# Sinkhorn balancing: every fourth round in the log domain, the three between as products on the last full round's exponentials

## The chip, the cores and the metric

The kernel runs on one core of a Trainium2 chip. The metric is the device time of one execution in microseconds. Before and after are timed on the same inputs.

## The reference, cut to what matters

The model has two layers over x of 8 sequences of 512 positions with 128 channels (float32). Each layer adds s * silu(g) to x: s is an attention branch, g a mixture-of-experts branch, both computed from the layer-normed x. The second layer's experts are routed by a Sinkhorn balancing of the cost of all 4096 tokens against 8 experts:

```python
def _sinkhorn(cost, n_iters=20, epsilon=0.05):
    la = cost / epsilon
    for _ in range(n_iters):
        la = la - logsumexp(la, axis=-1, keepdims=True)   # over the 8 experts
        la = la - logsumexp(la, axis=-2, keepdims=True)   # over the 4096 tokens
    return exp(la)
pi = _sinkhorn(-(xf @ gate_W.T))
_, top_idx = top_k(pi, 2)
out = sum over k of y[top_idx[:, k], token] * pi[:, k]    # y: the experts' outputs
```

The second layer's attention branch is a chunkwise delta rule (chunks of 32 positions, four heads of 32 channels): a triangular solve for each chunk, then a scan over the chunks that carries a state, beside it a short and a long filter of the values (5 and 64 taps), and a gate over the four results.

## The kernel before

The program is a row of stages, each a block of five instruction streams (TensorE, VectorE, ScalarE, GpSimd, the sync engine that issues loads) joined by a barrier: prepare, attn0, attn1, route, experts0, join0 for the first layer, and project1, `filter_and_solve`, `scan`, `gate1`, experts1 for the second. Each engine runs its own stream in the order in which it is written; waits on semaphores tie the streams together. There is no planner: the order is written out by hand.

The balancing is off the model's data path (only experts1 and the sorting before it need its result), so its 20 rounds are spread over two stages as a second thread in the streams. Class `Balance` holds them. The cost lies as [128 partitions, 32 tiles, 8 experts], 256 elements per partition. One round i of it is:

- `row_maxima` (L143 to L149, VectorE, five instructions): z = cost less the column potentials `cmb`; its maximum `rm` over the experts; z less `rm`; `zc` = cost less `rm`; `cm`, the maximum of `zc` over the tiles.
- `row_exps` (L185, ScalarE): ez = exp(z). `turn_max` (L123, TensorE): `cm` is transposed, to take its maximum over the partitions.
- `after_turn` (L151, VectorE): ez times `crec`, its sum over experts `rsum`, the reciprocal `rrec`; then the maximum of the transposed `cm` and its spread over a row, `topb`.
- `spread_max` (L127, TensorE) brings the column maxima back to all partitions; `after_spread` (L161, VectorE) copies them to `cmb` and subtracts them from `zc`; `column_exps` (L189, ScalarE): ez = exp(zc).
- `after_exps` (L166, VectorE): ez times `rrec`, and its sums over the tiles, `cpart`. `sum_columns` (L132, TensorE) adds these over the partitions with a matrix of ones.
- `after_sum` (L172, VectorE): the sums are copied from PSUM to `csum`, `crec` is their reciprocal, and the next round's `row_maxima` follows. Every fifth round (`FOLD` = 5: rounds 4, 9, 14 and 19) the sums' logarithms, which ScalarE takes in `logs` (L193), are folded into `cmb`, and `crec` is set to one.

`step` is a helper that lets VectorE wait for the instruction that it has just issued, where the next one needs its result.

In `filter_and_solve` rounds 0 to 4 run. VectorE's main work there is the triangular solve, 31 steps of a product (L2277) and a sum (L2281); 15 parts of rounds are put between its steps by the share of the solve that is done (L2271 and on). When the solve is over, the sync engine stores it (L2175), and the stage ends when the store has landed. TensorE computes the long filter, 16 groups of matmuls on bands loaded three ahead, with one of the round's three matmuls after each group (L2213).

In `scan` rounds 5 to 19 run: 5 to 7 before the first slot, then one in each slot. The loop goes over four position blocks t, and in each over q = 1 to 4 chunks and a start (q = 0 of the next t); `turn(t, q)` = 8 + 5t + q - 1 is the round of a slot, so (0,1) has round 8, (1,0) has 12, (1,4) has 16 and (2,2) has 19. A slot on TensorE is, in this order: `turn_max`; a filler (work for the next block: `turn_u`, `weights`, `values`; or an output step: `by_head`, `turn_back`); `spread_max`; `project` (L2450); `sum_columns`; `read` (L2461); `attend` (L2470); `update` (L2480); a second filler. On VectorE: `after_turn`; `advance` (L2603, the new state from the update); `after_spread` and `after_exps`; `adjust` (L2598, after project); `masked` (L2610, after attend of the slot before); `after_sum`. On ScalarE: `row_exps`, a copy of the filler's result, `column_exps`, `clear_at` (L2735, clears attend's accumulator after `masked`, and the next attend waits for it), `copy_rd`, `logs`, a copy of the second filler's result. After round 19, in (2,2), `settle` puts the final log values into z, and the sorting of the tokens takes the rounds' place in the slots. The sync queue loads the blocks, the solve's result (`c_inv`) among them, and moves the outputs out.

Of the kernel before, what the change touches and what calls it, by code (L numbers as in the profile page):

```python
# [15 lines left out]
P = 128  # L16
# [85 lines left out]
class Balance:  # L102

    FOLD = 5

    def __init__(self, nc, ctx, cost, ident):
# [6 lines left out]
        self.cm, self.cmb, self.cpart, self.csum, self.crec, self.clog = (  # L113
            sb(n, [P, NE2]) for n in ("cm", "cmb", "cpart", "csum", "crec", "clog"))
# [7 lines left out]

    def turn_max(self, pe, k_ps, i):  # L123
        pe.wait_ge(self.cm_ready, i + 1)
        self.nc.tensor.transpose(k_ps[0:NE2, 0:P], self.cm[:, :], self.ident[:, :]).then_inc(self.cmT_done, 1)

    def spread_max(self, pe, k_ps, i):  # L127
        pe.wait_ge(self.topb_ready, i + 1)
        self.nc.tensor.matmul(k_ps[:, 0:NE2], self.topb[:, :], self.ident[0:NE2, 0:NE2], start=True, stop=True)\
            .then_inc(self.cmb_done, 1)  # L130
# [20 lines left out]
    def after_turn(self, v, step, k_ps, i):  # L151
        ez = self.ez
        v.wait_ge(self.row_exp, i + 1)
        step(v.tensor_tensor(ez[:, :, :], ez[:, :, :], bc(self.crec[:, :], NT), ALU.mult))
        step(v.tensor_reduce(self.rsum[:, :], ez[:, :, :], AX.X, ALU.add))
        step(v.reciprocal(self.rrec[:, :], self.rsum[:, :]))
        v.wait_ge(self.cmT_done, i + 1)
        step(v.tensor_reduce(self.top[:, :], k_ps[0:NE2, 0:P], AX.X, ALU.max))
        v.tensor_scalar(self.topb[:, :], self.ones[0:NE2, :], self.top[:, 0:1], None, ALU.mult).then_inc(self.topb_ready, 1)

    def after_spread(self, v, step, k_ps, i):  # L161
        v.wait_ge(self.cmb_done, i + 1)
        step(v.tensor_copy(self.cmb[:, :], k_ps[:, 0:NE2]))
        v.tensor_tensor(self.zc[:, :, :], self.zc[:, :, :], bc(self.cmb[:, :], NT), ALU.subtract).then_inc(self.col_ready, 1)

    def after_exps(self, v, step, i):  # L166
        ez = self.ez
        v.wait_ge(self.col_exp, i + 1)
        step(v.tensor_tensor(ez[:, :, :], ez[:, :, :], bc(self.rrec[:, :], NE2, 2), ALU.mult))
        v.tensor_reduce(self.cpart[:, :], ez[:, :, :].rearrange("p t e -> p e t"), AX.X, ALU.add).then_inc(self.cpart_ready, 1)  # L170

    def after_sum(self, v, step, k_ps, i):  # L172
        v.wait_ge(self.csum_done, i + 1)
        step(v.tensor_copy(self.csum[:, :], k_ps[:, 0:NE2]))
# [3326 lines left out]
```

## Time and profile before

| | us |
|---|---|
| median of 3 runs | 2728.83 (2727.37 to 2734.5) |
| profiled execution | 2729.24 |
| its span, first to last instruction | 2727.4 |
| VectorE busy in the span | 1834.0 (67%) |
| TensorE busy in the span | 2026.2 (74%) |
| ScalarE busy in the span | 1178.4 (43%) |
| mean granted TensorE clock | 0.818 of full |

The time of an execution contains the span and a little before and after it. Times in rows are microseconds from the span's start. PE is TensorE, PEld its weight loads, DVE VectorE, ACT ScalarE, POOL GpSimd, SPq the sync engine's queue. Lnnn is the line of the kernel. A busy share is a mean over stages with different limits, so it is read by stage. Matmuls are pipelined, and their ends are modelled.

### The profile page before, as it was taken

The page shows a single profiled execution, that of the slowest core. Times are in us where ns is not written, and L with a number is a line of the kernel's source. Part 1 is how long each engine was busy: PE and PEld are TensorE (multiplying, and loading weights), DVE is VectorE, ACT ScalarE, POOL GpSimd, SP SyncE. Part 2 cuts the span into 40 slices and gives each one's busy share as a digit, 9 for nine tenths or more (in the row PEclk, how much of TensorE's full clock was granted, in tenths as well). Part 3 has the DMA queues.
Part 4 walks back from the last instruction along what each step waited for, and adds up shares of the span by engine and source line. Part 5 has one row for each costly group of instructions (what it writes and reads, how often), then busy time and mean ns, then how long its engine had stood idle before and what let it go on. Part 6 is the DMA issues. An engine that isn't in the chain of part 4 may idle for free. (4 is left out here: it accounts for less than half of the span.)

```text
span 2727.4 us, 45333 instructions
## 1 busy us (share of the span) xinstructions
PE 2026.2 (74%) x16029; PEld 1318.2 (48%) x16029; DVE 1834.0 (67%) x3692; ACT 1178.4 (43%) x2570; POOL 1011.7 (37%) x1227
## 2 busy tenths in 40 slices
PE   5388888799999999998778524764356647759990
PEld 3244445356665565565447423432244424448880
DVE  8788888477779779778326353989967649923333
ACT  3356666465656656656213232431123225533330
POOL 4611120365555766765613572000000017733330
PEclk8689999799999999999659755776565658769995
DMA  3311210893232140000119542344243111225543
GB/s 115 109 30 28 45 32 18 186 331 114 94 128 75 62 136 5 19 7 1 40 46 284 166 105 53 89 97 159 85 101 78 40 46 44 46 95 184 179 145 96
DMA packets 210728, 253.31 MB, mean 93 GB/s; under 512 B 81126, under 2 KB 186762, under 8 KB 208170
## 3 DMA queue, kind: packets, MB, share of 16 engines
q1 hardware_dynamic: 175818, 201.69, 25.4%
q0 software_dynamic: 15008, 34.31, 4.2%
q10 hardware_dynamic: 19680, 14.42, 1.7%
q8 instruction: 130, 2.13, 0.3%
q14 instruction: 92, 0.75, 0.1%
HBM read 193.03 MB, written 125.41 MB: 117 GB/s over the span
## 5 line engine op out<-in xcount | busy, mean ns | idle before, releaser
L1256 ACT ACTIVATE a_p<-a_s_ps,a_nmax 128x512 f32<-128x512 f32 (+3 forms) x512 | 267.7, 533 | 86.8 <-DVE a_nmax L1068 86.7
L1212 POOL TENSOR_SCALAR a_p<-a_p,a_rden 128x512 f32<-128x512 f32 (+3 forms) x512 | 274.4, 552 | 13.8 <-DVE a_rden L1075 12.9
L698 DVE TENSOR_REDUCE a_shift<-a_s_ps 128x2 f32<-128x1024 f32 (+3 forms) x256 | 202.2, 820 | 55.0 <-PE a_s_ps L605 53.1
L1269 ACT COPY a_e<-a_pt_ps 128x1024 f32<-128x1024 f32 (+2 forms) x192 | 153.8, 801 | 147.4 <-PE a_pt_ps L957 80.8
L763 ACT ACTIVATE a_e<-a_s_ps 128x1024 f32<-128x1024 f32 (+1 forms) x192 | 166.1, 884 | 110.4 <-PE a_s_ps L605 110.1
L1068 DVE TENSOR_REDUCE a_nmax<-a_s_ps 128x2 f32<-128x1024 f32 (+3 forms) x256 | 203.1, 814 | 12.9 <-PE a_s_ps L944 12.2
L957 PEld LDWEIGHTS a_pt_ps<-ident,a_p 128*128 128x128 f32 x1280 | 147.0, 142 | 114.3 <-issue 87.4
L939 PE MATMUL a_s_ps<-a_kT,a_qT 64*128 64x512 f32 (+3 forms) x1024 | 192.3, 471 | 6.4 <-ACT a_p L1256 2.4
L957 PE MATMUL a_pt_ps<-ident,a_p 128*128 128x128 f32 x1280 | 173.5, 275 | 16.2 <-ACT a_e L1269 15.6
L3306 DVE TENSOR_TENSOR f_act<-f_silu,f_gu 128x256 f32<-128x256 f32 x156 | 65.7, 421 | 167.2 <-ACT f_silu L3285 167.0
L1205 POOL TENSOR_TENSOR a_qT<-a_t 128x512 f32<-128x512 f32 x64 | 81.3, 1271 | 205.2 <-DVE a_t L1061 205.1
L972 PE MATMUL a_y_ps<-a_e,a_v 128*64 128x512 f32 (+3 forms) x1024 | 154.7, 445 | 2.3 <-ACT a_e L1269 2.3
L913 PE MATMUL a_x_ps<-a_xT,a_w 128*128 128x512 f32 x256 | 147.8, 660 | 7.3 <-DMA a_xT<-xfT_d 5.0
L3184 POOL DMA_INDIRECT y_d<-f_yr,f_xr x78 | 74.7, 958 | 179.5 <-DVE f_yr L3299 167.7
L3285 ACT ACTIVATE f_silu<-f_gu 128x256 f32<-128x256 f32 x156 | 59.9, 384 | 154.4 <-PE f_gu L3248 153.0
L605 PE MATMUL a_s_ps<-halfb 64*128 64x128 bf16 x2048 | 125.8, 226 | 0.0
L1205 POOL TENSOR_TENSOR a_kT<-a_t 128x512 f32<-128x512 f32 x64 | 81.2, 1269 | 104.1 <-DVE a_t L1061 103.8
L2395 POOL MEMSET c_inv<- 128x4096 f32 x1 | 3.5, 3511 | 304.0 <-POOLq L84 304.0
L939 PEld LDWEIGHTS a_s_ps<-a_kT,a_qT 64*128 64x128 f32 x1024 | 84.9, 186 | 60.9 <-issue 42.3
L605 PEld LDWEIGHTS a_s_ps<-halfb 64*128 64x128 bf16 x2048 | 93.7, 100 | 28.9 <-issue 5.2
L972 PEld LDWEIGHTS a_y_ps<-a_e,a_v 128*64 128x64 f32 x1024 | 68.7, 138 | 78.3 <-issue 61.3
L1256 ACT ACTIVATION_READ_ACCUMULATOR a_p<-a_s_ps,a_nmax 128x1 f32 x512 | 106.3, 208 | 0.0
(544 smaller groups left out, 5070.7 us busy)
## 6 DMA issues: line engine op xcount, KB each, us to landing
x_d<-in_zeros SPq DMA_DIRECT2D x124, 512.0 KB, 16.2
f_w<-in_wgud SPq DMA_DIRECT2D x39, 768.0 KB, 4.3
l_band<-in_fir_long SPq DMA_DIRECT2D x16, 768.0 KB, 4.1
x_w<-in_w POOLq DMA_DIRECT2D x78, 128.5 KB, 3.8
x_xr<-x_d SPq DMA_DIRECT2D x78, 128.0 KB, 3.9
y_d<-x_yr ACTq DMA_DIRECT2D x78, 128.0 KB, 3.8
parts_d<-p_parts SPq DMA_DIRECT2D x16, 384.0 KB, 2.5
a_qs<-parts_d SPq DMA_DIRECT2D x96, 64.0 KB
```

The costliest lines, as they stand in the source:

```text
L605: last = nc.tensor.matmul(out[:, h, at:at + P], st["halfb"][hh, 0, z, :], st["halfb"][hh, kind, z, :], start=False, stop=z == 1, skip_grou ...
L698: last = nc.vector.tensor_reduce(shift[n % 2][:, i, :], bank_of("q", g)[:, :, c:c + (i + 1) * P], AX.X, ALU.max, negate=True)
L763: nc.scalar.activation(e[n % 4][:, :, at:at + w], bank_of("k", g)[:, :, 0:w], ACT.Exp, scale=scale)\
L913: nc.tensor.matmul(X[:, :], w[:, k, c * P:(c + 1) * P], xT[b % 2][:, :], start=True, stop=True)\
L939: nc.tensor.matmul(out[:, h, c:c + width(i)], qT[s][hh, i * P:(i + 1) * P], kT[s][hh, 0:width(i)], start=(at == 0), stop=False, skip_group ...
L957: last = nc.tensor.transpose(pt_ps[:, h, at], p[g % 4][:, h, at], st["ident"][:, :])
L972: last = nc.tensor.matmul(Y[hh, j * P:S], v_[s][:, j, at:at + D1], e[n % 2][:, h, j, j * P:S], start=(j == 0), stop=(j == NB - 1), skip_gr ...
L1068: last = nc.vector.tensor_reduce(nmax[g % 4][:, 2 * at:2 * at + 2], s_ps[g % 2][:, :, c:c + width(i)], AX.X, ALU.max, negate=True)
L1205: nc.gpsimd.tensor_tensor(dst[:, :], t1[c][:, :], t2[c][:, :], ALU.add).then_inc(rot_ready, 1)
L1212: last = nc.gpsimd.tensor_scalar(piece, piece, rden[g % 4][:, 2 * at + h:2 * at + h + 1], 1.0, ALU.mult, ALU.mult)
L1256: last = nc.scalar.activation(p[g % 4][:, h, c:c + width(i)], s_ps[g % 2][:, h, c:c + width(i)], ACT.Exp, bias=nmax[g % 4][:, col], accum_ ...
L1269: last = nc.scalar.copy(e[n % 2][:, :, 0:i + 1, i * P:(i + 1) * P], pt_ps[:, :, c:c + width(i)].rearrange("p h (j q) -> p h j q", q=P))
```

## The change

Only rounds with i % 4 == 0 (`full`) keep the maxima, the two exponentials and TensorE's two matmuls for the maximum. `FOLD` becomes 4, and the folds of the logarithms come after rounds 3, 7, 11, 15 and 19. In a full round the exponential of `zc` stays in `ez`, untouched; products are written to a second tile, `ew`, which is z's memory. In the three rounds after it, a row step is ew = ez * crec, its sum over the experts and its reciprocal, and a column step ew = ez * rrec and its sums. The column sums are no longer copied: the reciprocal, and the copy for the logarithm, read PSUM, and the reciprocal is left out where the fold sets `crec` to one. The semaphores of the full rounds' steps count full rounds. ScalarE's stream in `scan` takes the logarithms of round 7 before the first slot.

```diff
--- before.py
+++ after.py
@@ -101,7 +101,7 @@
 
 class Balance:
 
-    FOLD = 5
+    FOLD = 4
 
     def __init__(self, nc, ctx, cost, ident):
         sb = lambda name, shape, dt=F32: ctx.enter_context(nc.sbuf_tensor("k_" + name, shape, dt))
@@ -110,8 +110,8 @@
         self.z, self.zc, self.ez = (sb(n, [P, NT, NE2]) for n in ("z", "zc", "ez"))
         self.ones = sb("ones", [P, P])
         self.rm, self.rsum, self.rrec, self.rlog = (sb(n, [P, NT]) for n in ("rm", "rsum", "rrec", "rlog"))
-        self.cm, self.cmb, self.cpart, self.csum, self.crec, self.clog = (
-            sb(n, [P, NE2]) for n in ("cm", "cmb", "cpart", "csum", "crec", "clog"))
+        self.cm, self.cmb, self.cpart, self.crec, self.clog = (
+            sb(n, [P, NE2]) for n in ("cm", "cmb", "cpart", "crec", "clog"))
         self.top, self.topb = sb("top", [NE2, 1]), sb("topb", [NE2, P])
         self.row_ready, self.row_exp, self.sums_ready, self.logs_ready = (
             sem(n) for n in ("row_ready", "row_exp", "sums_ready", "logs_ready"))
@@ -120,14 +120,19 @@
         self.col_ready, self.col_exp, self.cpart_ready, self.csum_done = (
             sem(n) for n in ("col_ready", "col_exp", "cpart_ready", "csum_done"))
 
+    def full(self, i):
+        return i % self.FOLD == 0
+
     def turn_max(self, pe, k_ps, i):
-        pe.wait_ge(self.cm_ready, i + 1)
-        self.nc.tensor.transpose(k_ps[0:NE2, 0:P], self.cm[:, :], self.ident[:, :]).then_inc(self.cmT_done, 1)
+        if self.full(i):
+            pe.wait_ge(self.cm_ready, i // self.FOLD + 1)
+            self.nc.tensor.transpose(k_ps[0:NE2, 0:P], self.cm[:, :], self.ident[:, :]).then_inc(self.cmT_done, 1)
 
     def spread_max(self, pe, k_ps, i):
-        pe.wait_ge(self.topb_ready, i + 1)
-        self.nc.tensor.matmul(k_ps[:, 0:NE2], self.topb[:, :], self.ident[0:NE2, 0:NE2], start=True, stop=True)\
-            .then_inc(self.cmb_done, 1)
+        if self.full(i):
+            pe.wait_ge(self.topb_ready, i // self.FOLD + 1)
+            self.nc.tensor.matmul(k_ps[:, 0:NE2], self.topb[:, :], self.ident[0:NE2, 0:NE2], start=True, stop=True)\
+                .then_inc(self.cmb_done, 1)
 
     def sum_columns(self, pe, k_ps, i):
         pe.wait_ge(self.cpart_ready, i + 1)
@@ -149,46 +154,52 @@
         v.tensor_reduce(self.cm[:, :], zc[:, :, :].rearrange("p t e -> p e t"), AX.X, ALU.max).then_inc(self.cm_ready, 1)
 
     def after_turn(self, v, step, k_ps, i):
-        ez = self.ez
-        v.wait_ge(self.row_exp, i + 1)
-        step(v.tensor_tensor(ez[:, :, :], ez[:, :, :], bc(self.crec[:, :], NT), ALU.mult))
-        step(v.tensor_reduce(self.rsum[:, :], ez[:, :, :], AX.X, ALU.add))
+        ez, ew = self.ez, self.z
+        if self.full(i):
+            v.wait_ge(self.row_exp, i // self.FOLD + 1)
+        step(v.tensor_tensor(ew[:, :, :], ez[:, :, :], bc(self.crec[:, :], NT), ALU.mult))
+        step(v.tensor_reduce(self.rsum[:, :], ew[:, :, :], AX.X, ALU.add))
         step(v.reciprocal(self.rrec[:, :], self.rsum[:, :]))
-        v.wait_ge(self.cmT_done, i + 1)
-        step(v.tensor_reduce(self.top[:, :], k_ps[0:NE2, 0:P], AX.X, ALU.max))
-        v.tensor_scalar(self.topb[:, :], self.ones[0:NE2, :], self.top[:, 0:1], None, ALU.mult).then_inc(self.topb_ready, 1)
+        if self.full(i):
+            v.wait_ge(self.cmT_done, i // self.FOLD + 1)
+            step(v.tensor_reduce(self.top[:, :], k_ps[0:NE2, 0:P], AX.X, ALU.max))
+            v.tensor_scalar(self.topb[:, :], self.ones[0:NE2, :], self.top[:, 0:1], None, ALU.mult).then_inc(self.topb_ready, 1)
 
     def after_spread(self, v, step, k_ps, i):
-        v.wait_ge(self.cmb_done, i + 1)
-        step(v.tensor_copy(self.cmb[:, :], k_ps[:, 0:NE2]))
-        v.tensor_tensor(self.zc[:, :, :], self.zc[:, :, :], bc(self.cmb[:, :], NT), ALU.subtract).then_inc(self.col_ready, 1)
+        if self.full(i):
+            v.wait_ge(self.cmb_done, i // self.FOLD + 1)
+            step(v.tensor_copy(self.cmb[:, :], k_ps[:, 0:NE2]))
+            v.tensor_tensor(self.zc[:, :, :], self.zc[:, :, :], bc(self.cmb[:, :], NT), ALU.subtract).then_inc(self.col_ready, 1)
 
     def after_exps(self, v, step, i):
-        ez = self.ez
-        v.wait_ge(self.col_exp, i + 1)
-        step(v.tensor_tensor(ez[:, :, :], ez[:, :, :], bc(self.rrec[:, :], NE2, 2), ALU.mult))
-        v.tensor_reduce(self.cpart[:, :], ez[:, :, :].rearrange("p t e -> p e t"), AX.X, ALU.add).then_inc(self.cpart_ready, 1)
+        ez, ew = self.ez, self.z
+        if self.full(i):
+            v.wait_ge(self.col_exp, i // self.FOLD + 1)
+        step(v.tensor_tensor(ew[:, :, :], ez[:, :, :], bc(self.rrec[:, :], NE2, 2), ALU.mult))
+        v.tensor_reduce(self.cpart[:, :], ew[:, :, :].rearrange("p t e -> p e t"), AX.X, ALU.add).then_inc(self.cpart_ready, 1)
 
     def after_sum(self, v, step, k_ps, i):
         v.wait_ge(self.csum_done, i + 1)
-        step(v.tensor_copy(self.csum[:, :], k_ps[:, 0:NE2]))
-        step(v.reciprocal(self.crec[:, :], self.csum[:, :]))
         if i % self.FOLD == self.FOLD - 1:
             v.tensor_copy(self.rlog[:, :], self.rsum[:, :])
-            v.tensor_copy(self.clog[:, :], self.csum[:, :]).then_inc(self.sums_ready, 1)
+            v.tensor_copy(self.clog[:, :], k_ps[:, 0:NE2]).then_inc(self.sums_ready, 1)
             v.wait_ge(self.logs_ready, i // self.FOLD + 1)
             step(v.tensor_tensor(self.cmb[:, :], self.cmb[:, :], self.clog[:, :], ALU.add))
             step(v.memset(self.crec[:, :], 1.0))
-        if i + 1 < SINKHORN:
+        else:
+            step(v.reciprocal(self.crec[:, :], k_ps[:, 0:NE2]))
+        if i + 1 < SINKHORN and self.full(i + 1):
             self.row_maxima(step)
 
     def row_exps(self, a, i):
-        a.wait_ge(self.row_ready, i + 1)
-        a.activation(self.ez[:, :, :], self.z[:, :, :], ACT.Exp).then_inc(self.row_exp, 1)
+        if self.full(i):
+            a.wait_ge(self.row_ready, i // self.FOLD + 1)
+            a.activation(self.ez[:, :, :], self.z[:, :, :], ACT.Exp).then_inc(self.row_exp, 1)
 
     def column_exps(self, a, i):
-        a.wait_ge(self.col_ready, i + 1)
-        a.activation(self.ez[:, :, :], self.zc[:, :, :], ACT.Exp).then_inc(self.col_exp, 1)
+        if self.full(i):
+            a.wait_ge(self.col_ready, i // self.FOLD + 1)
+            a.activation(self.ez[:, :, :], self.zc[:, :, :], ACT.Exp).then_inc(self.col_exp, 1)
 
     def logs(self, a, i):
         if i < SINKHORN and i % self.FOLD == self.FOLD - 1:
@@ -2775,6 +2786,7 @@
             copy_u(0, 1)
             column_exps(first + 2)
             copy_rd(0, 0)
+            logs(first + 2)
             for t in range(NB):
                 more = t + 1 < NB
                 if t:
```

## Rows read from the trace of the kernel before

**Rows 1.** Busy time by stage: filter stage, start, balanced slots, rest of scan, experts1.
```profile
1842.00:1979.00 137.00, 49.60 (x585) 33.87 (x585) 126.01 (x187) 22.32 (x54) 0.00 (x0) 0.55 0.33 124
1979.00:2016.00 37.00, 18.86 (x256) 12.86 (x256) 26.13 (x67) 9.14 (x17) 5.41 (x5) 0.64 0.57 134
2016.00:2144.00 128.00, 85.01 (x1117) 61.74 (x1121) 90.55 (x216) 37.42 (x69) 1.10 (x2) 0.55 0.24 59
2144.00:2203.00 59.00, 37.66 (x585) 30.36 (x581) 29.83 (x60) 14.34 (x23) 0.53 (x1) 0.62 0.15 37
2437.00:2659.00 222.00, 221.47 (x1297) 184.59 (x1296) 77.56 (x192) 69.02 (x192) 70.88 (x74) 1.00 0.50 166
```

**Rows 2.** Timeline of VectorE, filter stage: start, length, instruction, idle before it.
```profile
1874.13 0.17 DVE L174 COPY k_csum<-l_k_ps 128x8 f32<-128x8 f32 x1
...
1874.57 0.42 DVE L145 TENSOR_TENSOR k_z<-cost,k_cmb 128x256 f32<-128x256 f32 x1
...
1876.80 1.83 DVE L2277 TENSOR_TENSOR s<-l_inv,l_m 128x1088 f32<-128x1088 f32 x2
...
1884.30 0.28 DVE L158 TENSOR_REDUCE k_top<-l_k_ps 8x1 f32<-8x128 f32 x1
...
1884.82 2.16 DVE L2277 TENSOR_TENSOR s<-l_inv,l_m 128x1216 f32<-128x1216 f32 x2
...
1891.87 0.17 DVE L163 COPY k_cmb<-l_k_ps 128x8 f32<-128x8 f32 x1
...
1892.98 0.42 DVE L169 TENSOR_TENSOR k_ez<-k_ez,k_rrec 128x256 f32<-128x256 f32 x1 [0.48 <-ACT k_ez L191]
...
1972.97 0.18 DVE L177 COPY k_rlog<-k_rsum 128x32 f32<-128x32 f32 x1
...
1973.96 0.42 DVE L145 TENSOR_TENSOR k_z<-cost,k_cmb 128x256 f32<-128x256 f32 x1
```

**Rows 3.** Timeline of the sync engine's queue, from filter stage to scan.
```profile
1972.66 0.33 SPq L2175 DMA_DIRECT2D t_d<-l_inv  x1
1979.77 0.33 SPq L2352 DMA_DIRECT2D c_vb<-tok_d  x1
```

**Rows 4.** Timeline of TensorE, scan: fillers (L2416) and attention groups (L2470).
```profile
1991.45 1.94 PE L2416 MATMUL c_bulk_ps<-c_inv,c_vb 128*32 128x128 f32 x32
...
2016.33 1.24 PE L2470 MATMUL c_ds_ps<-c_qT,c_kT 32*128 32x128 f32 x16 [0.90 <-ACT c_ds_ps L2735]
...
2018.35 1.79 PE L2416 MATMUL c_bulk_ps<-c_inv,c_vb 128*32 128x128 f32 x32
...
2020.94 1.08 PE L2416 MATMUL c_bulk_ps<-c_inv,c_vb 128*32 128x128 f32 x32 [0.60 <-ACT c_turned L2747]
...
2028.82 1.24 PE L2470 MATMUL c_ds_ps<-c_qT,c_kT 32*128 32x128 f32 x16 [0.90 <-ACT c_ds_ps L2735]
...
2042.86 1.24 PE L2470 MATMUL c_ds_ps<-c_qT,c_kT 32*128 32x128 f32 x16 [0.90 <-ACT c_ds_ps L2735]
...
2061.56 1.24 PE L2470 MATMUL c_ds_ps<-c_qT,c_kT 32*128 32x128 f32 x16
...
2073.60 1.24 PE L2470 MATMUL c_ds_ps<-c_qT,c_kT 32*128 32x128 f32 x16 [0.90 <-ACT c_ds_ps L2735]
...
2143.61 1.24 PE L2470 MATMUL c_ds_ps<-c_qT,c_kT 32*128 32x128 f32 x16 [0.90 <-ACT c_ds_ps L2735]
...
2153.93 1.24 PE L2470 MATMUL c_ds_ps<-c_qT,c_kT 32*128 32x128 f32 x16 [1.92 <-ACT c_ds_ps L2735]
...
2164.28 0.73 PE L2470 MATMUL c_ds_ps<-c_qT,c_kT 32*128 32x128 f32 x16
```

**Rows 5.** Timeline of VectorE, scan: two idle times in slots, with their releasers.
```profile
2021.15 0.42 DVE L154 TENSOR_TENSOR k_ez<-k_ez,k_crec 128x256 f32<-128x256 f32 x1 [3.24 <-ACT k_ez L187]
...
2030.74 0.17 DVE L180 TENSOR_TENSOR k_cmb<-k_cmb,k_clog 128x8 f32<-128x8 f32 x1 [2.42 <-ACT k_clog L197]
```

**Rows 6.** DMA issues of the scan: count, KB each, median us to landing.
```profile
c_inv<-t_d SPq DMA_DIRECT2D x16, 128.0 KB, 5.2
```

## The prediction, on record before the change was timed

> **What bounds the kernel now.** I read the stage table first, since the change touches only the balancing, which runs inside two stages: the filter stage, 1842 to 1979, and the scan stage, 1979 to 2203 [rows 1]. In the filter stage VectorE is busy 126.0 of 137 us while TensorE is busy 49.6; in the balanced part of the scan, 2016 to 2144, VectorE is busy 90.6 and TensorE 85.0 of 128, so neither fills it; from 2144 to 2203, where no round is left, VectorE falls to 29.8 of 59. Second I read VectorE's timeline of the filter stage [rows 2]: the triangular solve (L2277) and the parts of a round stand end to end, so each instruction taken out there moves the end of the solve, and the end of the solve starts the store of its result. Third, the sync queue [rows 3]: the store is issued at 1972.66 and the next stage's first load at 1979.77, 7.1 us later. What VectorE does after 1972.6 is under that cover and costs nothing; what it does before counts in full. Fourth, TensorE in the scan [rows 4]: the distance between two of its attention groups (L2470) is the length of one slot. I name a slot by (t,q), as the loops do. Last, where VectorE stands idle in a slot [rows 5].
>
> The sum is made against the profiled execution's 2729.24 us, 0.4 above the median 2728.83 of the runs.
>
> **Filter stage: rounds 0 to 4.** Rounds 1, 2 and 3 become product rounds; 0 and 4 stay full. Out of VectorE, from start to start in one round [rows 2]: the five instructions of the maxima, 1874.57 to 1876.80, 2.23 us; the spread of the column maximum, 1884.30 to 1884.82, 0.52; the copy, the subtraction and the wait for ScalarE's exponential, 1891.87 to 1892.98, 1.11. That is 3.86 a round, 11.58 for three. The copy of the column sums goes in four rounds: 0.17 by its row and 0.03 to the next instruction, 0.20, so 0.80. Added: the fold of logarithms now comes after round 3, inside the covered solve; it takes 1972.97 to 1973.96, 0.99, less the 0.24 that copy and reciprocal leave when the copy is out (1874.13 to 1874.57 is 0.44), which a folding round no longer has: +0.75. The reciprocal now reads PSUM; by the copies from PSUM the difference is a few hundredths at most, and I count it as nothing. After round 4 the five maxima instructions go too, but behind the solve, under the store: nothing. If that cover were gone they would give 2.23 more. Sum: 11.58 + 0.80 - 0.75 = 11.6 us. Bounds: were the fold to wait for ScalarE as in the scan, 2.42 [rows 5], on top of a short wait that the 0.99 holds, some 2 us less, 9.6; were the fold free, 12.4. I take 11.6, since ScalarE has little to do in this stage (22 of 137 us, [rows 1]) and can have the table of the logarithm in place.
>
> TensorE loses its two short groups in product rounds and runs ahead of VectorE; its 49.6 us of work have 125 us to fit in, so it is no bound.
>
> **Scan stage: rounds 5 to 19.** Full now are 8 in slot (0,1), 12 in (1,0), 16 in (1,4). Folds come after 7, 11, 15 and 19, so (0,4) and (1,3) gain one, (0,2) and (1,2) lose one, (2,2) keeps its own, and there is a new one before the first slot.
>
> A slot without a round is in the trace: (2,3), attention 2143.61 to 2153.93, 10.32 us, set by the loop update, two filler groups, project, adjust, mask, clear, attention. With rounds, slots at q=2 take 12.49 (2016.33 to 2028.82) and at q=3, behind a fold, 14.04 (to 2042.86); the two slots q=4 and q=0 together 18.70 (to 2061.56); q=1 12.04 (to 2073.60). The pattern repeats: 3 x 12.5 + 2 x 14.0 + 2 x 18.7 + 2 x 12.04 = 127 us, which are the 127.28 from 2016.33 to 2143.61 [rows 4].
>
> *q=2 and q=3.* VectorE's state update in these slots stands behind the first half of the round, which waits for the row exponential (idle 3.24 at 2021.15, [rows 5]), which ScalarE runs behind a copy of a filler's result. In a product round that half has no exponential and no maximum, some 1.3 us that fit before the update. The second half, two instructions, some 1.0, fits while TensorE projects. So these slots fall to the slot without a round: q=3 to 10.3, saving 3.7 twice, 7.4. At q=2 the second filler already runs in 1.08 against the first one's 1.79 [rows 4], and project can follow it at once; I put these at 9.3, saving 3.2 three times, 9.6 (bounds: 10.32, saving 2.2, and 8.5, saving 4).
>
> *q=4 with q=0.* By the row without rounds this pair takes 10.35 (2153.93 to 2164.28), but it now holds a fold and a full round. Counting from the attention of (0,3): by_head(0,0), the first of two output groups, can start about +6.3 (project, the sum and the mask before it), the logarithms behind it are there at +8.3, the 2.23 of the maxima follow, and TensorE, which waits for the column maximum before the second output group, starts that at about +11.3, and attention comes, as now, some 5.3 after that: an estimate of 16.7 instead of 18.7; for the second pair, with the full round in its first slot, 17.0. Saved 2.0 + 1.7 = 3.7 (bounds 0 and 2 x 8.35).
>
> *q=1.* Add-out, then the first half, update, second half, mask, clear: VectorE sets it, and loses the 0.52 and 1.11 of above: 1.6 twice, 3.2.
>
> *The start.* Rounds 5 to 7 before the first slot lose their maxima, but the first filler waits for the solve's blocks to come back. They are issued when the stage has begun (1979.77, [rows 3]) and GpSimd has cleared their tile, take 5.2 us to land [rows 6], and the filler starts at 1991.45 now [rows 4]; I let it come half a microsecond earlier, no more. From there TensorE no longer waits for three short groups, about 3.5 us; the new fold with its two ScalarE tables gives back about 2. Saved 2.0 (bounds 0 and 4).
>
> Slot (0,1) is a full round as before; (2,3) to the end has no rounds: nothing. Behind the scan, the output's copies and the loads of the next stage start as much earlier as the scan ends.
>
> Sum for the scan: 9.6 + 7.4 + 3.7 + 3.2 + 2.0 = 25.9. With the filter stage 37.5: 2729.24 - 37.5 = 2691.7, and from the median 2691.3. I forecast **2691 us**.
>
> **A rule weighed.** In the scan TensorE's granted clock is 0.55 of full, near its lower level of 1.2 GHz, and it stands at 1.00 in the last stage, where it is busy 221.5 of 222 us [rows 1]; the same 32 matmuls take 1.79 to 1.94 us and 1.08 us [rows 4]. The Trainium skill, TensorE: Matmul & The Clock Gate (Part 1, What's actually happening), says that the throttled rate is the default and that activity releases it. By that rule closing TensorE's waits raises its clock, the first rival below, 2679; by the rows of slots without rounds, where it is still 0.62, little of it. No row of before shows the closed-up slots.
>
> **Rivals.**
> 1. *The clock rises as the gaps close.* For: the groups of 32 shrink by 0.7 to 0.9, and a q=2 or q=3 slot has two such, two of half the size and project, some 2.5 in all; four slots that have not yet profited, the two pairs (2 each with their output groups) would give some 12 more. 2679. Against: in slot (2,3), without a round, both fillers still ran at the lower level.
> 2. *The scan is set by something else.* If loads, ScalarE's copies or the order on TensorE hold every slot at its present length, only the filter stage is won: 2729 - 11.6 = 2717. For: VectorE is not full in the scan [rows 1]. Against: the slot without a round is 2 to 4 us shorter with the same loads and copies.
> 3. *Half of the scan.* The folds, which are now five, put their wait of 2.42 and the 2.23 of maxima onto slots that I shortened, and the pairs win nothing: 25.9 - 3.7 - 4 x 2.4 = 12.6; with the filter stage 24, 2705.
> 4. *Slower: the last stage runs at the lower clock.* It now starts at another moment; it is TensorE's alone, 222 us at granted clock 1.00 [rows 1]. The same groups take 1.8 times as long at the lower level, so a stretch of T us costs 0.8 T; from 47 us of such a stretch on the 37.5 are gone, and 70 us give 2691 + 56 = 2747. Against: nothing in that stage is touched, and its gaps are none.
> 5. *No change*, were balancing off the path altogether: contradicted by the filter stage.
>
> **Chances and range.** The forecast's case, 2683 to 2700, has 0.72; rival 1 0.10; rival 2 0.07; rival 3 0.06; rival 4 0.03; rival 5 0.02. The terms' bounds make 2683 to 2700 (scan 18 to 35); reaching into rivals 1 and 3 the range is 2680 to 2704, which leaves out under 2 in 10. A change of 0.3%, 8 us, is about what the spread of the runs (2727.37 to 2734.5) lets one tell. Rivals 1, 2 and 3 are all faster by more: faster 0.94, within 0.03, slower 0.03.
>
> **What would show it.** The filter stage from VectorE's first memset to the store some 11.6 us shorter, VectorE still without gaps; the scan to its last output some 26 shorter; attention to attention near 9.3 at q=2, 10.3 at q=3, 17 for the pairs, 10.4 at q=1; only five rows each of the maxima, 10 exponentials and 5 folds. Wrong would be: idle time of VectorE before the reciprocal of the column sums, a granted clock in the scan well off 0.55, fold waits over 2.5 us, or a last stage of another length than 222 us.

## The result and the profile after

The changed kernel took 2679.7 us as the median of four runs (2677.2 to 2682.4) beside 2728.1 for the kernel before, a ratio of 0.9827 (95% interval 0.9814 to 0.9839): 48.4 us faster, where 37.5 were forecast, and just under the low end of the range, 2680. Timed a second time (E9 below), the same code took 2685.3 (2681.0 to 2693.1), ratio 0.9850 (0.9830 to 0.9870), 42.8 us. The median of the nine runs together is 2682.4, inside the range. The gain is thus some 43 to 48 us, 5 to 11 over the forecast.

The profiled run's span went from 2727.4 to 2680.8. Stage by stage, the answer to [rows 1] (columns: window, length, busy time of PE, PEld, DVE, ACT and POOL, granted clock, DMA share, GB/s):

```profile
1842.00:1966.00 124.00, 45.49 (x576) 31.71 (x576) 111.95 (x148) 24.69 (x49) 0.00 (x0) 0.61 0.35 133
1966.00:2000.00 34.00, 16.29 (x255) 11.43 (x259) 17.66 (x46) 8.83 (x15) 5.41 (x5) 0.65 0.71 146
2000.00:2099.00 99.00, 63.40 (x1113) 49.05 (x1112) 58.19 (x119) 30.48 (x49) 1.10 (x2) 0.70 0.41 76
2099.00:2158.00 59.00, 33.33 (x565) 26.17 (x557) 29.93 (x60) 13.93 (x23) 0.53 (x1) 0.68 0.17 37
2391.00:2613.00 222.00, 220.91 (x1295) 184.44 (x1294) 77.58 (x192) 68.74 (x191) 71.32 (x75) 1.00 0.49 166
```

The balanced slots shrink from 128 us to 99, VectorE's work there from 90.6 to 58.2; the granted clock is 0.70 instead of 0.55, which the forecast did not count on. The last stage is the same 222 us at full clock. VectorE's timeline of the filter stage shows the new fold inside the solve, the answer to the last lines of [rows 2]; the sync queue shows the store and the next stage's first load, the answer to [rows 3]:

```profile
1931.70 0.18 DVE L184 COPY k_rlog<-k_rsum 128x32 f32<-128x32 f32 x1
...
1932.35 0.17 DVE L187 TENSOR_TENSOR k_cmb<-k_cmb,k_clog 128x8 f32<-128x8 f32 x1 [0.39 <-ACT k_clog L208]
...
1932.69 0.42 DVE L150 TENSOR_TENSOR k_z<-cost,k_cmb 128x256 f32<-128x256 f32 x1
```

```profile
1959.01 0.33 SPq L2186 DMA_DIRECT2D t_d<-l_inv  x1
1966.16 0.33 SPq L2363 DMA_DIRECT2D c_vb<-tok_d  x1
```

The fold costs 0.99, as reckoned. From VectorE's first memset (1842.02 before, 1839.30 now) to the store are 119.7 us against 130.6; from the store to the load 7.15 against 7.11, the cover that was assumed. In the scan (TensorE's timeline, the answer to [rows 4]) slot (0,3) is now this, and the balancing's longest wait in a slot is the fold's, the answer to [rows 5]:

```profile
2008.57 0.73 PE L2481 MATMUL c_ds_ps<-c_qT,c_kT 32*128 32x128 f32 x16 [1.82 <-ACT c_ds_ps L2746]
...
2009.68 1.08 PE L2427 MATMUL c_bulk_ps<-c_inv,c_kb 128*32 128x128 f32 x32
2011.55 1.08 PE L2427 MATMUL c_bulk_ps<-c_inv,c_kb 128*32 128x128 f32 x32 [0.80 <-ACT c_wT L2763]
...
2015.79 0.73 PE L2481 MATMUL c_ds_ps<-c_qT,c_kT 32*128 32x128 f32 x16 [1.82 <-ACT c_ds_ps L2746]
```

```profile
2062.34 0.17 DVE L187 TENSOR_TENSOR k_cmb<-k_cmb,k_clog 128x8 f32<-128x8 f32 x1 [2.86 <-ACT k_clog L208]
```

The slot takes 7.22 us instead of 14.04, no wait for a maximum is in it, and its groups run at 1.08, where the lower level of the clock gives 1.94 [rows 4]. What VectorE waits for has changed too. By the waits view of the balanced slots (waiter, releaser; us, times, longest), first before, then after, the waits for ScalarE's row exponential are gone in this trace, and VectorE waits for TensorE's update and project:

```profile
DVE k_ez L154 <- ACT k_ez L187: 19.4, 9, 3.4
```

```profile
DVE c_state L2614 <- PE c_ds_ps L2491: 9.6, 6, 1.9
DVE c_ua L2609 <- PE c_ws_ps L2461: 8.7, 5, 2.6
```

### The profile page after: what moved, and what is told of

The parts are those of the page before. It is cut to its first block and busy times, and to the rows that moved or that the text cites. A ratio compares the mean times of both kernels' runs of the same rounds, so it can differ in the third digit from the quotient of the medians.

```text
span 2680.8 us, 45048 instructions
## 1 busy us (share of the span) xinstructions
PE 1982.3 (74%) x15984; PEld 1293.1 (48%) x15984; DVE 1781.3 (66%) x3536; ACT 1172.3 (44%) x2544; POOL 1011.5 (38%) x1227
## 5 line engine op out<-in xcount | busy, mean ns | idle before, releaser
L968 PE MATMUL a_pt_ps<-ident,a_p 128*128 128x128 f32 x1280 | 173.8, 275 | 17.3 <-ACT a_e L1280 16.7
L3196 POOL DMA_INDIRECT y_d<-f_yr,f_xr x78 | 74.7, 957 | 179.4 <-DVE f_yr L3311 167.6
L1752 POOL DMA_INDIRECT j_yg<-y_d,pos x96 | 91.5, 953 | 37.5 <-issue 28.9
```

Source lines behind the costliest of these rows:

```text
L968: last = nc.tensor.transpose(pt_ps[:, h, at], p[g % 4][:, h, at], st["ident"][:, :])
```

## The experiments

Three questions were open: do the two stages add up; is the rest of the scan's gain the clock, or new waits taking some of it back; and what of the total belongs to the run. Each kernel below was timed five times, E5 seven times. "Scan" below is the distance from the sync queue's first load of the stage to the attention (3,3): 212.1 before, 180.8 in the first trace of the changed kernel.

**E1, the filter's rounds alone.**

```diff
-    FOLD = 4
+    FULL = (0, 4, 5, 6, 7, 8, 9, 10, 11, 12, 13, 14, 15, 16, 17, 18, 19)
+    FOLDS = (4, 9, 14, 19)
...
     def full(self, i):
-        return i % self.FOLD == 0
+        return i in self.FULL
```

> Only rounds 1, 2 and 3, those inside the triangular solve, become product rounds; round 4 and all of the scan's stay full, with folds after 4, 9, 14 and 19 as in the kernel before, so the fold stays behind the solve. Theory A (the two stages add up, each instruction taken out of the solve counts in full): from VectorE's first memset to the store 130.64 less 3 x 3.86 = 11.6, less the copies of the column sums (five, 1.0 at most) and with no fold inside, some 118.1; the time 2728 - 12.5 = 2715.6. The scan stays at 212 from its start to attention (3,3) and at a granted clock of 0.55. Theory B (the scan is helped by the shorter filter stage, through the state that it hands on or the moment at which loads arrive): the scan's 212 falls too, by 3 or more, and the time is under 2712. The route stage ahead of the filter, which stood 2.7 shorter in the changed kernel's trace, should have the length of the kernel before if that came from the change, and may have either length if it is a matter of the run.

Measured: 2718.5 (2710.4 to 2721.3), ratio 0.9956 (0.9943 to 0.9970). Filter 118.2, scan 212.3. VectorE's busy groups by line, the solve's 92 instructions, first in the kernel before, then in E1 (busy us, mean ns, idle before):

```profile
L2277 DVE TENSOR_TENSOR s<-l_inv,l_m 128x4 f32<-128x4 f32 (+30 forms) x46 | 48.5, 1080 | 0.6
L2281 DVE TENSOR_REDUCE l_inv<-s 128x4 f32<-128x4 f32 (+30 forms) x46 | 41.5, 929 | 1.1
```

```profile
L2298 DVE TENSOR_TENSOR s<-l_inv,l_m 128x4 f32<-128x4 f32 (+30 forms) x46 | 46.1, 1030 | 0.8
L2302 DVE TENSOR_REDUCE l_inv<-s 128x4 f32<-128x4 f32 (+30 forms) x46 | 43.6, 976 | 1.1
```

Theory A: the filter stage gives 12.5 alone by its trace (9.8 by the medians of the whole time), and hands the scan nothing. The solve itself, which no edit touches, takes 90.0 before, 89.7 here, 90.6 and 91.8 in the two traces of the changed kernel; what lies beside it falls from 40.6 to 28.5 here, and to 29.1 in both of those.

**E2, the scan's rounds alone.**

```diff
-    FOLD = 4
+    FULL = (0, 1, 2, 3, 4, 8, 12, 16)
+    FOLDS = (3, 7, 11, 15, 19)
```

> Only rounds of the scan become product rounds (full are 0 to 4, 8, 12 and 16; folds after 3, 7, 11, 15 and 19); in the filter stage rounds 0 to 4 stay full, with the fold of the changed kernel behind round 3. Theory A: the filter stage stays at 130.6 (five copies of 0.20 less, the fold inside 0.75 more, so 130.4), the scan takes 180.8 to attention (3,3) instead of 212.1, the granted clock there is 0.70, the slots at q=3 take 7.2 and 8.8; the time is 2728 - 31 = 2697. Theory B (the 5.4 by which the scan gained more than forecast come from what the filter stage hands on): the scan gains the forecast's 25.9, the time is 2702.

Measured: 2695.6 (2690.0 to 2704.7), ratio 0.9880 (0.9861 to 0.9899), 32.7 us faster. Filter 130.1; scan 176.4, slots at q=3 of 7.21 and 8.80, clock 0.70. Theory A, with the scan even 4.4 shorter than in the first trace. E1 and E2 add up to 42.5 by their medians, beside 48.4 and 42.8 for both together.

**E3, q and k loaded earlier.**

```diff
+            def load_k(t, q):
+                after(sp, at_done, NB * (t - 1) + q + 1 if t else 0)
+                sp.dma_start(kT[:, q, :, :], d["chan"][1, :, :, t * P + q * CH:t * P + (q + 1) * CH].rearrange("b c s -> c b s"))\
+                    .then_inc(qk_in, 16)
...
             def load_qk(t):
-                after(sp, at_done, NB * t)
+                for q in range(NB - 1):
+                    load_k(t, q)
                 after(sp, rd_done, NB * t)
+                after(sp, at_done, NB * t)
...
             for t in range(NB):
-                if t + 2 < NB:
-                    load_uw(t + 2)
                 if t + 1 < NB:
                     load_qk(t + 1)
+                if t + 2 < NB:
+                    load_uw(t + 2)
```

> The changed kernel, with the loads of q and k issued earlier: three of the four pieces of k as soon as the slot that reads them is over, and q and the last piece of k ahead of the next block's k, v and inverse instead of behind them. Theory A (in the shortened scan the loads of q and k come too late: 6.7 us of waits on k before the reads, in three places, none before): the three waits go, slots (2,0), (3,0) and (3,1) shorten, the time is 2679.7 - 6, some 2674. Theory B (the waits stand where something else would end at the same moment, the fold or the maxima of the pairs): they go, and waits on VectorE's maxima take their place; the time stays within 2 of 2679.7. Theory C: k, v and the inverse, now behind, come late in their turn, and the time is longer than 2680.

Measured: 2681.9 (2676.3 to 2686.8), ratio 0.9817 (0.9804 to 0.9831): no change against the first 2679.7. TensorE's waits on k, by the waits view of the scan (waiter, releaser; us, times, longest), stand in the changed kernel's first trace as the first line and in its second trace (E9) as the second; in E3 there are none.

```profile
PE c_rd_ps L2472 <- DMA c_kT<-chan_d: 6.7, 3, 3.8
```

```profile
PE c_rd_ps L2472 <- DMA c_kT<-chan_d: 1.0, 2, 0.5
```

So the waits differ by run at the same code. Where they stood, E3 is shorter than the first trace: (3,0) with (3,1) 19.0 against 22.6. But its scan is 179.1, not 174: in this run the slots (1,2) and (1,3) got the clock of 0.50 and took 10.26 and 10.25, against 9.66 and 8.76. The second trace of the changed kernel, without this edit, had 0.50 in the same two slots, and 19.6 for (3,0) with (3,1); its scan is 179.4. So 3.0 of the 3.6 in the two slots came without the edit, and beside a run with a like clock the earlier loads gave the scan 0.3. No theory was quite right.

**E4, TensorE kept busy in the scan; E5, the same in the kernel before.**

```diff
+            def warm(bank, n):
+                for _ in range(n):
+                    nc.tensor.matmul(bank[:, 3 * P:4 * P], st["identb"][:, :], st["identb"][:, :], start=True, stop=True)
...
                 after(pe, rd_ready, t * NB + q)
+                if q == 0 and t:
+                    warm(rd_ps, 20)
...
+                if t or q:
+                    warm(rd_ps, 8)
...
+                        pe.wait_ge(ua_ready, t * NB + q)
+                        warm(ws_ps, 6)
```

> The changed kernel with added matmuls in the scan whose product nobody reads (bf16 128 x 128, into columns of a PSUM bank that nobody uses there): 8 ahead of each read, 20 where TensorE would wait for the maxima or the loads at the start of a block, 6 ahead of a project. They are work added, no result. Theory A (the granted clock in the scan, 0.70 in the changed kernel and 0.55 before, is set by how little TensorE does between its groups, and its slots are longer for it): the clock in 2000 to 2099 rises over 0.80, the 32-matmul groups take 1.08 instead of 1.8, the scan to attention (3,3) shortens by 3 to 10 and the time is 2670 to 2677. Theory B (the clock follows, but the slots are set by VectorE, ScalarE and loads): the clock rises and the time stays within 2. Theory C: the added groups lie on the path and cost what they take, some 0.5 us a slot, 2685 to 2690.

> The kernel before, with the added matmuls of the busy-TensorE run at the same places of its scan (work added, no result). It has all its rounds full. Theory A (the clock shortens a slot only once VectorE's maxima are out of it; with them the slots at q=2 and q=3 are VectorE's and ScalarE's): the granted clock of the scan rises from 0.5 to 0.6 up to 0.7 or more, the slots at q=2 and q=3 stay at 12.4 and 14.0 within 0.7, the pairs at 18.7 within 1, the scan at 212 within 4, and the time at 2728 within 4. Theory B (a good part of the gain is the clock, whatever VectorE does): slots at q=3 fall by 1.5 to 3, the pairs by 2, the scan to 200, the time to some 2716. Theory C: the clock stays at 0.5, since TensorE's gaps are as long as VectorE's chain, and the time rises by the cost of the added groups, 5 or more.

Measured, E4: 2684.3 (2680.0 to 2684.8), ratio 0.9827 (0.9814 to 0.9841); scan 180.0. E5: 2718.2 (2716.6 to 2723.3), ratio 0.9971 (0.9960 to 0.9982); scan 208.7. Stretches from attention (0,0) to (3,3): the kernel before, E5, the changed kernel, E4.

```profile
2004.38:2191.88 187.50, 121.32 (x1684) 90.40 (x1680) 124.97 (x288) 52.33 (x93) 1.64 (x3) 0.58 0.22 54
```

```profile
2002.23:2185.41 183.18, 130.93 (x1996) 100.18 (x1992) 124.72 (x288) 52.79 (x92) 1.64 (x3) 0.72 0.23 54
```

```profile
1987.19:2146.94 159.75, 95.60 (x1657) 73.90 (x1653) 92.07 (x191) 48.41 (x78) 1.63 (x3) 0.70 0.36 65
```

```profile
1989.12:2148.15 159.03, 110.70 (x1969) 86.30 (x1965) 91.98 (x191) 48.44 (x78) 1.64 (x3) 0.81 0.34 66
```

E5 tells most. With the mean clock at 0.72, more than the changed kernel has, the kernel before keeps a scan of 208.7, 3.4 shorter. Its slots (0,3) and (1,3):

```profile
2026.07:2040.10 14.03, 10.04 (x147) 7.52 (x148) 9.33 (x23) 6.17 (x10) 0.00 (x0) 0.62 0.47 113
2082.67:2095.77 13.10, 9.83 (x147) 7.46 (x147) 9.32 (x23) 6.29 (x10) 0.00 (x0) 0.63 0.43 110
```

Where they were 14.04 and 14.03 at 0.50, the changed kernel has 7.22 and 8.76. The work taken out of VectorE, 125 to 92 us, is therefore most of what shortened the scan (theory A for the scan as a whole). The 3.4 is the clock's gain less what the added groups cost, and these two slots did not reach the changed kernel's 1.00 and 0.81; E8 below has one at 0.94. The time does not fit theory A: by the medians E5 is 8.0 under the kernel before. Of the 7.1 by which its traced span is shorter, 3.7 lies ahead of the filter stage. In E4 the clock rises by 0.11, and the scan falls by 0.8: (1,3) falls to 7.81, but (0,2) and (0,3), already at 0.77 and 1.00, pay 0.59 each for the added groups. That is theory B for the time, by the ratio, and theory C for those two slots. By the row, more work for TensorE between its groups raised the granted clock, 0.58 to 0.72. The Trainium skill, TensorE: Matmul & The Clock Gate (Part 1, What's actually happening), says that activity releases the throttle, and these traces agree.

**E6, the edits of E3 and E4 together on the changed kernel.**

> The changed kernel with both the earlier loads of q and k and the added matmuls in the scan. By the slots of the runs so far: the earlier loads take the waits on k away (the slots (3,0) and (3,1) together 19.0 instead of 22.6), but in that run the clock stood at 0.52 and the q=3 slot after the first pair took 10.25 instead of 8.76; with the added matmuls it was 1.00 and 7.81, but the waits on k were there (slot (3,0) 11.98). Theory A (two separate effects that add): (1,3) 7.8, (3,0) 9.5 to 10, the second pair 16 to 17, the scan to attention (3,3) 176 to 177 against 180.8, the time 2675. Theory B (what is taken off at one place comes back as a wait for VectorE's maxima or ScalarE at the next): the scan stays at 179 to 181, the time at 2680.

Measured: scan 176.7, clock 0.82, no wait on k, as theory A has it, but (2,0) took 19.33; and the time was 2683.6 (2677.9 to 2685.4), ratio 0.9836 (0.9822 to 0.9850), as theory B has it. Its filter stage begins at 1843.9, 4.6 later than in the changed kernel's trace, all of it in stages that no edit touches. Five runs do not resolve the 4 us of a scan against that.

**E7, four product rounds behind each full one.**

```diff
-    FOLD = 4
+    FULL = (0, 5, 10, 15)
+    FOLDS = (4, 9, 14, 19)
```

> The changed kernel with its full rounds at 0, 5, 10 and 15 and folds after 4, 9, 14 and 19: one full round and one fold fewer; round 4, inside the solve, is a product round, and the first fold stands behind the solve. In the scan the full rounds fall into the start and the slots (0,3) and (1,3), where the changed kernel has product rounds, and the slot (0,1) and the pairs have product rounds alone. Theory A (each part costs what the trace shows wherever it stands): filter 119.7 less 3.86 less 0.75 = 115.1; start 2 longer (the full round 5 for the fold that goes); (0,1) 2 shorter, (0,3) and (1,3) 9 to 10, (0,2) and (1,2) 1 to 2 longer, the pairs 1.5 each shorter; the scan within 3 of 180.8, the time 2672 to 2678. Theory B (a full round belongs in a pair, where TensorE has other work to do; at q=3 it costs the whole 14.0 that such a slot took before): (0,3) and (1,3) 13 to 14, the scan 186 to 190, the time 2680 to 2685.

Measured: 2675.6 (2665.8 to 2677.4), ratio 0.9802 (0.9786 to 0.9819); filter 114.5, scan 176.8. Slot (0,3), with a full round, takes 14.05 at a clock of 0.50, 3.8 more than a slot at q=3 with a product round at 0.50 (10.25, E9). TensorE's timeline shows three waits for the round, 3.1 in all, that the changed kernel's slot above does not have:

```profile
2002.41 1.24 PE L2491 MATMUL c_ds_ps<-c_qT,c_kT 32*128 32x128 f32 x16 [1.18 <-ACT c_ds_ps L2756]
...
2007.05 0.37 PE L139 MATMUL c_k_ps<-ident,k_cm 128*8 128x128 f32 x1 [0.67 <-DVE k_cm L164]
...
2010.73 0.59 PE L144 MATMUL c_k_ps<-ident,k_topb 8*128 8x8 f32 x2 [1.45 <-DVE k_topb L176]
...
2013.95 0.60 PE L149 MATMUL c_k_ps<-k_cpart,k_ones 128*128 128x8 f32 x2 [1.00 <-DVE k_cpart L189]
...
2016.46 1.24 PE L2491 MATMUL c_ds_ps<-c_qT,c_kT 32*128 32x128 f32 x16 [0.90 <-ACT c_ds_ps L2756]
```

Theory B had that slot, theory A the time: (1,3) took 12.27, but (0,1) fell from 12.40 to 7.71, and the pairs, with product rounds alone, took 12.75 and 12.04, against 15.7 and 18.6. The filter term came near what was reckoned (115.1).

**E8, the edits of E3, E4 and E7 together.**

> All three together: full rounds at 0, 5, 10 and 15, earlier loads of q and k, added matmuls in the scan. Theory A (they add): the filter 115.1, the clock of the scan 0.75 or more, no waits on k, the scan 174 to 178, the time 2667 to 2672, the fastest. Theory B (the limits of the scan take turns, so that only the filter's 4.6 is won over the changed kernel): 2675 to 2677.

Measured: 2673.3 (2670.4 to 2675.7), ratio 0.9803 (0.9790 to 0.9815); filter 114.6, scan 171.4, clock 0.82. The scan is under theory A's, the time between the two: the stretch behind attention (3,3) is 538.4 here, 533.9 in the first trace of the changed kernel. Slot (0,3), a full round behind a fold as in the kernel before, stands here at almost the full clock:

```profile
2003.11:2015.38 12.27, 6.63 (x147) 4.82 (x147) 9.32 (x23) 6.21 (x11) 0.00 (x0) 0.94 0.08 12
```

So this slot takes 14.04 at 0.50 and 12.27 at 0.94 with a full round, and 7.22 at 1.00 with a product round (7.81 with the added groups, E4). The clock alone takes 1.8 off it and the two together 6.8; the round alone, by the 3.8 at 0.50 above, would take 3.8. From 0.73 on the clock takes nothing more off a slot with a full round: the same 12.27 stands, without added groups, at 0.74 in E7's (1,3) and at 0.73 in E10's (0,3).

**E9, the changed kernel again, without an edit.**

> The changed kernel itself once more, beside the runs below. Both theories give 2680. What it is for: stages that no kernel here edits. If the route stage, the first gate and the project stage end within 1 of their times in the changed kernel's first trace, then the 2.7 that the filter stage started earlier there, and differences of 3 to 7 among the other kernels, belong to the kernels; if they move by 2 or more with the same code, they belong to the run, and so does that part of what was gained over the forecast.

Its times stand in the result above. The same code gave: filter stage from 1838.38, 120.9 long; scan 179.4; behind it 537.8. Slot (1,3) shows the clock by itself, the same instructions at two mean clocks. Windows of slots (0,3) and (1,3), first trace, then second:

```profile
2008.57:2015.79 7.22, 4.60 (x131) 3.75 (x131) 5.06 (x10) 2.49 (x5) 0.00 (x0) 1.00 0.27 81
2051.66:2060.42 8.76, 6.13 (x131) 5.09 (x131) 4.20 (x8) 2.49 (x5) 0.00 (x0) 0.81 0.23 66
```

```profile
2008.14:2015.36 7.22, 4.60 (x131) 3.75 (x131) 5.05 (x10) 2.50 (x5) 0.00 (x0) 1.00 0.29 82
2051.73:2061.98 10.25, 8.28 (x130) 6.64 (x130) 4.19 (x8) 2.48 (x5) 0.00 (x0) 0.50 0.25 73
```

```profile
2053.75 1.94 PE L2427 MATMUL c_bulk_ps<-c_inv,c_kb 128*32 128x128 f32 x32
2056.48 1.94 PE L2427 MATMUL c_bulk_ps<-c_inv,c_kb 128*32 128x128 f32 x32 [0.80 <-ACT c_wT L2763]
```

A slot at q=3 with a product round takes 7.22 at 1.00, 8.76 at 0.81 and 10.25 at 0.50; the fillers of the last one (the fence just above) take 1.94 instead of 1.08. And the first gate, where nothing is edited, took 194.3 in the first trace and 198.2 in the second, by the same 512 matmuls:

```profile
2176.90:2371.20 194.30, 130.15 (x512) 79.61 (x512) 167.18 (x261) 109.24 (x141) 135.79 (x120) 0.77 0.18 43
```

```profile
2175.50:2373.70 198.20, 142.88 (x512) 87.95 (x512) 167.44 (x261) 109.29 (x141) 135.94 (x120) 0.72 0.18 42
```

So part of the time belongs to the run, as the second case of the expectation has it. Ahead of the filter stage the same holds, though the moves cancel there: VectorE's first instruction behind the barrier near 1310 is at 1308.70 in the first trace and 1311.09 in the second, and the filter stage follows 530.6 and 527.3 later, so that it starts only 0.9 apart.

**E10 to E12, versions that might beat both.** E10 is E7 with E3's loads; E11 has full rounds where the scan has pairs (its edit is below, beside E10's loads); E12 adds E4's matmuls to E11.

```diff
-    FOLD = 4
+    FULL = (0, 5, 11, 17)
+    FOLDS = (4, 10, 16, 19)
```

> Full rounds at 0, 5, 10 and 15 and the earlier loads of q and k, without the added matmuls. The run with these full rounds had two waits on k, 4.2 in all, in slot (3,0), where it took 11.85 against 9.6 with the earlier loads, and (3,1) 11.01 against 9.40. Theory A (the waits are worth what they show): the scan to attention (3,3) 173 against 176.8, the time 3 less than with the five-round folds alone, 2672. Theory B (without added work the clock falls when the waits go, and gives the gain back): 175.5 to 177, 2675.

> Full rounds at 0, 5, 11 and 17, folds after 4, 10, 16 and 19, with the earlier loads: the full rounds of the scan stand in its start and in its two pairs, none in a single slot. By the slots so far a full round costs 14.05 and 12.27 against 7.2 to 10.3 at q=3, 12.4 against 7.7 at q=1, and in a pair 15.7 to 17.8 against 12.0 to 12.75, there together with the fold's wait. Theory A (TensorE's output groups in a pair cover part of the maxima): (0,3) 8 to 10.3, (1,3) 7.2 to 8.8, pairs 15.7 to 17, the scan 170 to 174, the time 2669 to 2672. Theory B (a full round costs some 4.5 wherever it stands, and a fold in front of it 2 more): the scan as with full rounds at q=3, 175 to 177, the time 2675.

> The same with the added matmuls in the scan (work added, no result). Theory A (the clock stays over 0.75 and slots without maxima take 7.8 at q=3 and 9.1 to 9.6 at q=1 and q=2, but each pays some 0.6 for the added groups where the clock was high already): the scan within 2 of that without them, the time the same. Theory B (the clock is worth more than the added groups cost): the scan 3 to 5 shorter, the time 2666.

Measured beside E9, whose fastest run took 2681.0:

| | median (range) | ratio to before | filter | scan |
|---|---|---|---|---|
| E10 | 2667.5 (2666.3 to 2671.5) | 0.9782 (0.9766 to 0.9798) | 115.7 | 170.8 |
| E11 | 2673.3 (2669.3 to 2678.2) | 0.9805 (0.9787 to 0.9823) | 114.9 | 173.8 |
| E12 | 2671.3 (2669.1 to 2676.5) | 0.9793 (0.9778 to 0.9808) | 114.4 | 170.9 |

E10 is the fastest, 17.7 under E9. By the two traces (17.5) 5.2 of this is the filter, 8.6 the scan, and 4.1 the stretch behind it, the first gate again at its shorter length (194.0), so at most some 13 to 14 are the edit's. Against E7 the scan is 6.0 shorter, where theory A had 3.8. In E11 slots (0,3) and (1,3) take 7.21 each, and the pairs 16.79 and 15.64 where E10 has 11.57 and 12.43: theory A for the slots, (0,3) shorter still, and for the scan, whose 173.8 is at its upper end. Beside E10 nothing is won: moving the full rounds to the pairs wins 10.6 at q=3 and costs 8.4 in the pairs, and slots at q=1 and (2,3), at a lower clock in that run (0.67 and 0.50 against 0.82 to 0.97), cost 3.8 more. E12's scan is 2.9 under E11's, between its two theories, and its time does not differ from E11's.

## Why the forecast was right, and where it was short

The sizes, by the traces that have these rounds in the scan (us saved against the kernel before):

| term | forecast | first trace | E9 | E2 |
|---|---|---|---|---|
| filter stage | 11.6 | 10.9 | 9.8 | |
| start, to (0,1) | 2.0 | 3.1 | 3.8 | 3.6 |
| q=2, three slots | 9.6 | 10.5 | 8.2 | 8.8 |
| q=3, two slots | 7.4 | 12.1 | 10.6 | 12.1 |
| two pairs | 3.7 | 3.1 | 4.0 | 5.0 |
| q=1, two slots | 3.2 | 3.1 | 3.6 | 3.7 |
| (2,3) | 0 | 1.1 | 1.8 | 1.8 |
| (2,3) to (3,3) | 0 | -1.6 | 0.8 | 0.8 |
| scan | 25.9 | 31.3 | 32.7 | 35.7 |

**Filter: right.** Without the solve's own instructions, 40.6 became 29.1 in both traces, 11.5 for the 11.6. The 0.7 and 1.8 that are missing are the solve's 92 instructions, which run 0.6 and 1.8 longer there than in the trace before. The cover behind the store held.

**Scan: the mechanism right, q=3 under-sized.** I let a q=3 slot fall to 10.3, the length of (2,3) without a round, and gave it no bound. That slot stood at a granted clock of 0.50:

```profile
2143.61:2153.93 10.32, 7.60 (x129) 6.40 (x129) 4.92 (x11) 5.81 (x10) 0.00 (x0) 0.50 0.01 2
```

At 0.50 the new slot is 10.25, as forecast; but (0,3) had 1.00 in the first trace, in E2, E3 and E9, and takes 7.2. Two slots at 0.50 would save 7.6, as forecast; the 4.5 above that in the first trace are the clock's, 3.0 at (0,3) and 1.5 at (1,3). It also gives (2,3) its 1.8 (8.54 at 1.00). The sentence that failed is "by the rows of slots without rounds, where it is still 0.62, little of it". Nor is the scan's 18 to 35 the sum of the bounds given: those make 17 to 43, and E2 measured 35.7. (The chances of the cases that are faster add up to 0.95, not 0.94.)

**q=2: right in sum, by a mix.** No slot of these three traces has the 9.3: (0,2) takes 8.98 in each, at 0.76 to 0.77, and (1,2) 9.66 at 0.68 in the first trace and 10.26 at 0.50 in E9. That the three come to 8.2 to 10.5 for the 9.6 is partly luck.

**Start: short by 1 to 2.** It lost 3.1 to 3.8, inside the bound of 4; the first filler begins at +10.75 of the stage's first load against +11.68 before, nearly twice the half microsecond that I gave it.

**Pairs: right in sum, each by itself off.** The first took 15.7 for 16.7; the second 18.6, 17.8 and 16.8 for 17.0. In the 18.6 are 1.6 of waiting for k. The forecast holds no wait for k in the scan; before and in E1, with the longer slots, there is none. In E9 and E2, with the same rounds, this pair has none either, so it is not the new slots alone that bring it.

**Rival 1, half true.** That its 2679 is almost the first median is luck. The clock did rise, 0.55 to 0.70 over the balanced slots (0.60 over the same slots in E9). It came at q=3 and (2,3), while the pairs, from which the rival took 12, stayed at 0.50 to 0.67 and gave 3 to 5. Against slots of their kind at 0.50 (10.25 at q=2 and q=3, 10.31 for (2,3)) those of the first trace, E9 and E2 are 9, 6 and 8 us shorter in all; about this much of the 31 to 36 came with the clock, some of it in the forecast already by q=2's 9.3. Rivals 2 to 5 are out: each of these slots is shorter than before, so none was held at its length; (1,3), which gained a fold, takes in E9 the 10.25 that (1,2) takes without one, and the pairs won 3 to 5; the last stage is 222 us at 1.00; and E1's filter stage alone is 12.5 shorter.

**The signs of being wrong.** Three of the four showed in the first trace: the clock at 0.70, fold waits of 2.56 and 2.86 where 2.5 was named, and idle time before the reciprocal of the column sums, 10.0 in the start, where TensorE still waits for the solve's blocks, and 2.6 in the second pair. The first belongs to the gain that was missed; the fold's wait rose by under half a microsecond; and the pair's idle time stands behind the read that waits for k (0.8 in E9, where that wait is not).

**Outside the change.** In the first trace the filter stage began 2.7 earlier, and the stretch behind the scan was 1.7 shorter; in E9 3.6 earlier and 2.3 longer. Over all fourteen traces its first memset lies between 1837.1 and 1844.4, by code that is the same up to there. That is the part of the measured gain that the sum could not hold: of the first trace's 46.6, 4.4.

What stays open is why one slot gets the full clock and the same slot a block later, or in another run, does not. The runs show what a level costs, not what chooses it.

## What to carry to other kernels

Take a slot's length from a slot without the work, as was done here, but read the granted clock of that slot too, and work the sum out at both levels: here 7.2 and 10.25 for the same 131 matmuls. A higher clock bought little while another engine's chain stood in front (1.8 us of a slot's 14.04), and more once it was gone (3.0 of 10.25), so take the chain out first. And before a few microseconds are given a cause, look at how far stages that nobody edited move between traces of the same code.

## What the runs showed of the hardware

- One instruction list, different mean granted clocks by run: 194.3 and 198.2 us for a stage at 0.77 and 0.72, 8.76 and 10.25 for a slot at 0.81 and 0.50.
- VectorE's 92 solve instructions, unchanged, took 89.7 to 91.8 us in four traces (the kernel before, E1, the changed kernel twice).
- Loads of q, 512 KB, issued behind the block's other loads took 7.0 and 6.3 us (median of four) to land in the two traces of the changed kernel; issued ahead of them, in E3, 4.2, while the two value and key loads of the block (`c_vb`, `c_kb`), then behind, took 5.2 and 6.1 against 3.6 and 5.3 in the first trace.
